# The third of four mixtures of experts, from all tokens through all experts to blocks of 32 token-expert pairs

## The diff under test

The third mixture works on pairs of a token and an expert. While the second mixture runs, the core counts its pairs for each expert, ranks them, and gives each a column: the first 32 pairs of each of the 8 experts go to that expert's own block, the rest to up to 12 overflow blocks of 32, each of which belongs to one expert found at run time. The 20 blocks make 5 quads of four blocks. A 0/1 matrix moves the token rows into their columns, the same matrix, weighted and transposed, adds the answers up for each token. The hidden layer of 1,024 is cut into 4 passes of 256, for each of which all 8 experts' weights (4 MB) stand in one of two sets. In each of the 4 x 5 quad steps, TensorE makes the up product of 4 blocks on its 4 column groups (weights of 256 columns moving), turns the hidden values and makes the down product the same way. For the overflow quads (3 of 5) VectorE and ScalarE copy the owner's weights, at an address from a register, into a two-deep ring: VectorE 5 and ScalarE 3 copies of 128x512 for each such quad. The weights of the third mixture are laid out by pass on the host; a set is refilled when all quads of its pass and all copies from it are done. The transposed tokens and the spread weights of this mixture are no longer made.

The diff, cut to its core:

```diff
+
+OVER = 6
+OVERS = 12
+QUADS = (E + OVERS) // GROUPS
+PAIR_SLOTS = QUADS * GROUPS * GROUP
+OVER_SLOTS = OVERS * GROUP
+PASSES = {2: 4}
+QUAD_ORDER = (0, 2, 1, 3, 4)
+PIECE, PIECE_UP = 1024, 512
+COPIES_UP = {"dve": (0, 1, 2), "act": (3,)}
+COPIES_DOWN = {"dve": (0, 1), "act": (2, 3)}
+TURN_STEP = 6
+COUNT_AT = 3
+AT_PLACE = 12
 LN_EXP = "natural_log_exp_and_others"
...
+def quad_steps(L):
+
+    return [(p, q) for p in range(PASSES[L]) for q in QUAD_ORDER]
+
+
+def overflow_steps(L):
+
+    return [n for n, (p, q) in enumerate(quad_steps(L)) if q >= 2]
...
     M.rot, M.rot_c, M.rot_s = [
         wide_values[0:KP, i * quarter:(i + 1) * quarter].rearrange("p (t d) -> p t d", t=NB * KT) for i in range(3)]
     M.squares = M.rot_s
+    M.up_ring = wide_values[:, 0:2 * GROUPS * PIECE_UP].rearrange("p (n g k h) -> p n g k h", n=2, g=GROUPS, k=KD)
+    dn_ring = wide_values[:, 2 * GROUPS * PIECE_UP:]
+    M.dn_ring = [[half.rearrange("p (g c d) -> p g c d", g=GROUPS, c=2) for half in (dn_ring, M.wset[n][:, 0:GROUPS * 2 * D])]
+                 for n in range(2)]
...
+def quad_weights(M, L, p, q, g):
+
+    if q < 2:
+        piece = M.pass_set[p % 2][:, (4 * q + g) * PIECE:(4 * q + g + 1) * PIECE]
+        return [part.rearrange("p (k h) -> p k h", k=2) for part in (piece[:, 0:PIECE_UP], piece[:, PIECE_UP:])]
+    half = overflow_steps(L).index(quad_steps(L).index((p, q))) % 2
+    return M.up_ring[:, half, g, :, :], M.dn_ring[L % 2][half][:, g, :, :]
+
+
+def wait_quad(eng, M, L, p, q):
+
+    if q == QUADS - 1:
+        eng.wait_ge(M.filled.sem, M.filled.at(f"an{L}.{p}"))
+    else:
+        eng.wait_ge(M.quad_done.sem, M.quad_done.at((L, p, q)))
+
...
-    if L < 3:
+    if L in PASSES:
+        p, half = divmod(e, 2)
+        wait_quad(eng, M, L, p, half)
+        for who in ("act", "dve"):
+            eng.wait_ge(M.dn_copied[who].sem, M.dn_copied[who].at((L, p, QUADS - 1)))
...
+    wait_quad(sp, M, 2, PASSES[2] - 1, QUADS - 1)
...
+    def gather(L):
+
+        pe.wait_ge(M.placed.sem, M.placed.at(L))
+        names = [n for n, _ in gather_units(L)]
+        for name in names:
+            free(name)
+        own = GROUPS * GROUP * 2
+
+        def products(b, k, name):
+            columns = M.places[:, b, 0:own] if name == names[0] else M.places[:, b, own:]
+            out = bank(M, name)[:, k * own:(k + 1) * own] if name == names[0] else bank(M, name)[:, 0:OVER_SLOTS]
+            return pe.matmul(out, M.xn[:, b, k * 128:(k + 1) * 128], columns,
+                             start=b == 0 and (name != names[0] or k == 0), stop=b == NB - 1,
+                             skip_group_check=name == names[0])
+
+        for b in range(NB):
+            pe.wait_ge(M.xn_ready.sem, M.xn_ready.at((f"f{L}", b)))
+            for k in range(KD):
+                op = products(b, k, names[0])
+            if b == NB - 1:
+                op.then_inc(M.filled.sem, M.filled.one(names[0]))
+            for k in range(KD):
+                op = products(b, k, names[1 + k])
+                if b == NB - 1:
+                    op.then_inc(M.filled.sem, M.filled.one(names[1 + k]))
+
+    def quad_up(L, p, q):
+        name = f"u{L}.{p}.{q}"
+        if q < 2:
+            wait_loaded(pe, M, L, 2 * p + q)
+        else:
+            for who in ("act", "dve"):
+                pe.wait_ge(M.up_copied[who].sem, M.up_copied[who].at((L, p, q)))
+        if p == 0:
+            for name_of, _ in gather_units(L)[0:1 if q < 2 else 3]:
+                empty(name_of)
+        weights = [quad_weights(M, L, p, q, g)[0] for g in range(GROUPS)]
+        fill(name, [(bank(M, name)[g * GROUP:(g + 1) * GROUP, 0:D],
+                     M.x_pairs[:, k, (GROUPS * q + g) * GROUP:(GROUPS * q + g + 1) * GROUP],
+                     weights[g][:, k, :], k == 0, k == KD - 1) for k in range(KD) for g in range(GROUPS)])
...
+    def quad_turn(L, i):
+        p, q = quad_steps(L)[i]
+        name = f"h{L}.{p}.{q}"
+        empty(f"u{L}.{p}.{q}")
+        turn(name, [(bank(M, name)[:, c * 128:(c + 1) * 128], M.hidden_q[:, i % 2, c * 128:(c + 1) * 128]) for c in range(2)])
+
+    def quad_down(L, i):
+        p, q = quad_steps(L)[i]
+        empty(f"h{L}.{p}.{q}")
+        last = q == QUADS - 1
+        if q >= 2:
+            for who in ("act", "dve"):
+                pe.wait_ge(M.dn_copied[who].sem, M.dn_copied[who].at((L, p, q)))
+        if last:
+            name = f"an{L}.{p}"
+            free(name)
+            out = bank(M, name)[:, 0:D]
+        else:
+            out = M.wide[:, q // 2, (q % 2) * D:(q % 2 + 1) * D]
+        for c in range(2):
+            for g in range(GROUPS):
+                w = quad_weights(M, L, p, q, g)[1]
+                op = pe.matmul(out[g * GROUP:(g + 1) * GROUP, :], M.hidden_qT[:, i % 2, c, g * GROUP:(g + 1) * GROUP], w[:, c, :],
+                               start=c == 0 and (last or p == 0 and q % 2 == 0),
+                               stop=c == 1 and (last or p == PASSES[L] - 1), skip_group_check=not last)
+        if last:
+            op.then_inc(M.filled.sem, M.filled.one(name))
+        else:
+            op.then_inc(M.quad_done.sem, M.quad_done.one((L, p, q)))
...
+    def scatter_quad(L, q, first, last):
+
+        who = answers_by(q)
+        pe.wait_ge(M.answers_kept[who].sem, M.answers_kept[who].at((L, q // 2 * 2)))
+        source = M.last_answers if q == QUADS - 1 else M.answers[:, q, :]
+        for b in range(NB):
+            name = f"y{L}.{b}"
+            op = pe.matmul(bank(M, name)[0:S, 0:D], M.placesT[:, b, q, :], source, start=first, stop=last)
+            if last:
+                op.then_inc(M.filled.sem, M.filled.one(name))
+
+    def mixture_of_quads(L):
+        steps = quad_steps(L)
+        n = len(steps)
+        gather(L)
+        for i in range(n + 1):
+            if i < n:
+                quad_up(L, *steps[i])
+            if 0 <= i - 1:
+                quad_turn(L, i - 1)
+            if 0 <= i - 2:
+                quad_down(L, i - 2)
+            if i == TURN_STEP:
+                turn_places(L)
+        for b in range(NB):
+            free(f"y{L}.{b}")
+            empty(f"sT{L}.{b}")
+        for q in range(2):
+            scatter_quad(L, q, q == 0, False)
+        quad_down(L, n - 1)
+        for q in range(2, QUADS):
+            scatter_quad(L, q, False, q == QUADS - 1)
+        after_mixture(L)
...
+    def copy_up(L, i):
+
+        p, q = quad_steps(L)[i]
+        d = overflow_steps(L).index(i)
+        if q == 2:
+            for half in range(2):
+                wait_loaded(act, M, L, 2 * p + half)
+        if d >= 2:
+            filled("u{}.{}.{}".format(L, *quad_steps(L)[overflow_steps(L)[d - 2]]))
+        for g in COPIES_UP["act"]:
+            start = M.owners[L][GROUPS * (q - 2) + g]
+            op = act.activation(M.up_ring[:, d % 2, g, :, :].rearrange("p k h -> p (k h)"),
+                                M.pass_set[p % 2][:, bass.ds(start, PIECE_UP)], ACT.Copy)
+        op.then_inc(M.up_copied["act"].sem, M.up_copied["act"].one((L, p, q)))
+
+    def copy_down(L, i):
+
+        p, q = quad_steps(L)[i]
+        d = overflow_steps(L).index(i)
+        if d >= 2:
+            wait_quad(act, M, L, *quad_steps(L)[overflow_steps(L)[d - 2]])
+        for g in COPIES_DOWN["act"]:
+            start = M.owners[L][GROUPS * (q - 2) + g]
+            op = act.activation(M.dn_ring[L % 2][d % 2][:, g, :, :].rearrange("p c d -> p (c d)"),
+                                M.pass_set[p % 2][:, bass.ds(start + PIECE_UP, PIECE - PIECE_UP)], ACT.Copy)
+        op.then_inc(M.dn_copied["act"].sem, M.dn_copied["act"].one((L, p, q)))
...
+    def mixture_of_quads(L):
+        steps, over = quad_steps(L), overflow_steps(L)
+        act.preload_act_table(ACT.Gelu)
+        copy_up(L, over[0])
+        s, o0, o1 = [n for n, _ in gather_units(L)]
+        own = GROUPS * GROUP * 2
+        keep(s, M.x_pairs[:, :, 0:own], bank(M, s).rearrange("p (k n) -> p k n", k=KD))
+        keep(o1, M.x_pairs[:, 1, own:], bank(M, o1)[:, 0:OVER_SLOTS])
+
+        for i, (p, q) in enumerate(steps):
+            name = f"u{L}.{p}.{q}"
+            keep(name, M.hidden_q[:, i % 2, :], bank(M, name)[:, 0:D], ACT.Gelu)
+            if i in over:
+                copy_down(L, i)
+            if i + 2 in over[1:]:
+                copy_up(L, i + 2)
+            if i == TURN_STEP:
+                for b in range(NB):
+                    name = f"sT{L}.{b}"
+                    keep(name, M.placesT[:, b, :, :], bank(M, name)[:, 0:QUADS * S].rearrange("p (q t) -> p q t", q=QUADS))
+        wait_quad(act, M, L, steps[-1][0], 1)
+        act.activation(M.answers[:, 0:2, :], M.wide[:, 0, :].rearrange("p (q d) -> p q d", q=2), ACT.Copy)\
+            .then_inc(M.answers_kept["act"].sem, M.answers_kept["act"].one((L, 0)))
+        act.preload_act_table_set(LN_EXP)
+        after_mixture(L)
...
+    def pick_given():
+
...
+    def place_pairs(L):
+
```

(164 more changed lines are left out.)

217 lines of the change are left out of this document (157 added, 60 removed).

## What the kernel has to compute

```python
def _L2_ffn_ref(x, scores, expert_weights, expert_indices, w1, w2, bias):
    SL, BS, HS, FF, E, TOPK = (512, 2, 256, 1024, 8, 2)
    sl, bs, hs = x.shape
    n_exp = w1.shape[0]
    top_k = expert_indices.shape[-1]
    xf = x.reshape(-1, hs)
    flat_idx = expert_indices.reshape(-1)
    flat_w = expert_weights.reshape(-1)
    order = jnp.argsort(flat_idx)
    tok = order // top_k
    tokens_per_expert = jnp.bincount(flat_idx, length=n_exp).astype(jnp.int32)
    xs = xf[tok]
    h = jax.nn.gelu(jax.lax.ragged_dot(xs, w1, tokens_per_expert), approximate=False)
    ys = jax.lax.ragged_dot(h, w2, tokens_per_expert)
    ys = ys * flat_w[order][:, None]
    out = jnp.zeros_like(xf).at[tok].add(ys)
    return out.reshape(sl, bs, hs) + bias
```

## The kernel as it stood

| | before |
| --- | --- |
| time, three runs | 591.97 us (590.18 to 592.43) |
| span of the profiled execution | 584.6 us on the slowest core |
| spans of the 8 cores | 578.7 to 584.6 us |
| mean granted TensorE clock | 0.937 to 0.944 |
| PE busy | 518.8 us, 89% |
| PEld busy | 452.3 us, 77% |
| DVE busy | 282.6 us, 48% |
| ACT busy | 223.7 us, 38% |
| POOL busy | 62.1 us, 11% |
| moved by DMA | 75.71 MB, 130 GB/s on average |
| chain that ended last | PE 76%, DVE 11%, ACT 6%, DMA 3%, issue 3% |

### Profiler output for the unedited kernel

One profiled execution on the slowest core, in us unless ns is written; L12 is line 12 of the kernel. 1 busy time (PEld: TensorE's weight loads), 2 busy tenths in 40 slices (PEclk: granted clock), 3 DMA queues, 4 the chain that ended last, 5 costly groups with the idle time before them and its releaser, 6 DMA issues.

```text
span 584.6 us, 9846 instructions; the slowest of 8 cores (578.7 to 584.6 us)
## 1 busy us (share of the span) xinstructions
PE 518.8 (89%) x3896; PEld 452.3 (77%) x3896; DVE 282.6 (48%) x666; ACT 223.7 (38%) x589; POOL 62.1 (11%) x49
## 2 busy tenths in 40 slices
PE   2999999879999989988999789939999999997695
PEld 2987877669999867767998667739999998775542
DVE  3768766444333677744123677352212115764522
ACT  3532545132212287842232376522112123775221
POOL 0400000500000092341000000060000000000000
PEclk9999999969999997997899799967999999999598
DMA  6621103852479920000479993000336999704071
GB/s 166 220 81 45 47 2 114 297 163 109 184 169 120 240 103 1 2 3 0 145 177 113 231 354 141 1 0 1 145 144 198 178 124 355 285 3 174 42 257 48
DMA packets 17717, 75.71 MB, mean 130 GB/s; under 512 B 3808, under 2 KB 11213, under 8 KB 12808
## 3 DMA queue, kind: packets, MB, share of 16 engines
q1 hardware_dynamic: 17672, 75.08, 47.2%
HBM read 66.00 MB, written 0.20 MB: 113 GB/s over the span
## 4 chain that ended last, share of the span: by engine, by line
PE 76%; DVE 11%; ACT 6%; DMA 3%; issue 3%; SPq 0%; DVEq 0%
PE ring L550 37%; PE wide L807 15%; PE ring L565 8%; PE wide L677 5%; PE wide L703 3%; PE wide L790 3%; DMA first_matrices<-in_experts 2%; PE wide L696 2%; ACT weights L1009 2%; DMA first_matrices<-in_wk 1%; DVE route_equal L1472 1%; PE ring L627 1%; DVE queries_or_hidden L1288 1%; ACT scores_kept L994 1%; DVE negmax L1280 1%
## 5 line engine op out<-in xcount | busy, mean ns | idle before, releaser
L1545 DVE TENSOR_TENSOR queries_or_hidden<-query_parts_or_active,attended_or_weights 128x400 f32<-128x400 f32 x48 | 27.5, 575 | 101.6 <-ACT query_parts_or_active L1100 67.3
L565 PE MATMUL ring<-ident,weights 100*121 100x100 f32 x384 | 66.3, 283 | 6.8 <-ACT weights L1009 5.8
L550 PE MATMUL ring<-xnT,first_matrices 128*128 128x200 f32 x352 | 67.0, 352 | 1.9 <-ACT attended_or_weights L1072 1.2
L550 PEld LDWEIGHTS ring<-xnT,first_matrices 128*128 128x128 f32 x352 | 64.7, 203 | 3.1 <-ACT attended_or_weights L1072 2.3
L565 PEld LDWEIGHTS ring<-ident,weights 100*121 100x121 f32 x384 | 54.2, 189 | 14.1 <-ACT weights L1009 11.1
L1288 DVE COPY queries_or_hidden<-ring 121x300 f32<-121x300 f32 x96 | 44.5, 464 | 25.3 <-PE ring L565 24.8
L550 PE MATMUL ring<-xnT,expert_slots 128*128 128x200 f32 x320 | 56.3, 333 | 0.0
L550 PEld LDWEIGHTS ring<-xnT,expert_slots 128*128 128x128 f32 x320 | 54.7, 191 | 0.0
L1280 DVE TENSOR_REDUCE negmax<-ring 100x1 f32<-100x361 f32 x96 | 48.8, 525 | 11.5 <-PE ring L550 11.2
L1009 ACT ACTIVATE weights<-scores_kept,negmax 100x361 f32<-100x361 f32 x64 | 38.0, 594 | 34.3 <-DVE negmax L1277 32.8
L807 PE MATMUL wide<-queries_or_hidden,first_matrices 128*128 128x200 f32 x256 | 48.2, 347 | 0.0
(11 more groups left out here) (215 smaller groups left out, 804.2 us busy)
## 6 DMA issues: line engine op xcount, KB each, us to landing
first_matrices<-in_experts SPq DMA_DIRECT2D x8, 2048.0 KB, 19.5
expert_slots<-in_experts SPq DMA_DIRECT2D x6, 2048.0 KB, 21.5
keys<-weights SPq DMA_DIRECT2D x48, 180.5 KB, 16.8
first_matrices<-in_experts SPq DMA_DIRECT2D x4, 1536.0 KB, 8.0
expert_slots<-in_experts SPq DMA_DIRECT2D x4, 1536.0 KB, 12.9
first_matrices<-in_experts SPq DMA_DIRECT2D x4, 1024.0 KB, 14.7
expert_slots<-in_experts SPq DMA_DIRECT2D x4, 1024.0 KB, 14.3
matrices<-in_matrices SPq DMA_DIRECT2D x3, 1280.0 KB, 17.7
```

The source lines that it names most:

```text
L550: op = pe.matmul(o, l, r, start=first, stop=last)
L565: op = pe.transpose(o, i, ident[0:rows, 0:rows])
L1545: dve.tensor_tensor(M.hidden[:, e % 2, 2 * u:2 * u + 2, :], a.rearrange("p (j t) -> p j t", j=2), M.weight_wide[:, e:e + 1, :].broadcast_t ...
```

## Measured

Run time went down by 5.2%.

The changed kernel took 560.75 us in the median of 4 runs (558.52 to 561.8), the kernel before 592.2 us in 4 (590.18 to 593.39): ratio 0.9477 with a 95% interval of 0.9441 to 0.9514, or 31.5 us less. The two profiled executions are 25.7 us apart (584.6 and 558.9 us).

What follows compares the result with a forecast made beforehand. TensorE was taken to bound the third mixture, whose terms summed to 69 us in place of 104, 35 us less. That gave 557 us, set at 560 us for hand-offs between four engines, range 549 to 575 us.

Steps and rivals of the forecast that it cites:

- Quad steps at the fourth mixture's price: Third mixture: 20 quad steps at 2.37 us each, as the fourth mixture already runs them, 47.4 us in all.
- Gather 4 us and scatter 5 us: Third mixture: estimated 4 us ahead of the steps with copies out of PSUM, 5 us for the scatter with its waits.
- Routing off the path: Routing moves into the second mixture and the attention, with 3 us allowed there, register loads included.
- The copies as a limit: Third mixture's passes: VectorE, about 12.5 us against TensorE's 11.9, can just become the limit; 4 us added, GpSimd's key work included.
- Weights of the later passes: Third mixture: 4.2 MB take 11 to 13 us to land, with some 11 us available; 4 us added for the third pass.
- Key transfers queued behind: Third mixture: the key transfers that queue behind the weights add 2 us.

## Looking back

### Why the prediction was right, and where its terms were off

The main cause. The third mixture became short because it works on 640 columns of token-expert pairs (20 blocks of 32) instead of 1,600 (8 experts by 200 tokens), and because its products of 32 rows run four at a time on TensorE's column groups. A quad step takes 2.26 us; with the same products, all written to one column group, it took 7.39 us, and the stretch from the gather to the next layer's context product grew from 76.3 us (median of the cores) to 158.2 us. Before the change, the corresponding work took 105 us from the last normalised token on; it is now 75.7 us, so blocks of 32 alone, without the column groups, would have been slower than before. That 29.3 us is nearly the whole of the 31.5 us that the median fell. The Trainium skill, "TensorEngine Tiling (Array Packing)", section "Theoretical Speedup", promises up to 4x for a small dimension of 32 or less; the trace agrees: 3.54 us against 1.00 us for an up product (3.5x), 3.48 against 0.89 us for a down product (3.9x).

The forecast of 560 us with 549 to 575 us held: 560.75 us. The sum behind it was less good than its result. It had the third mixture and its routing at 69 us in place of 104, 35 us less. Point by point:

- Quad steps at the fourth mixture's price, 47.4 us for 20. Right: steps free of waits run at 2.23 to 2.45 us. With the key transfers, GpSimd's key work and the weights of the last two passes cut to a sixteenth or less, the whole stretch took 56.8 us on every core, 9.4 us above 47.4, where the prediction had 9 for the gather and the scatter.
- Gather 4 us and scatter 5 us. About right: 3.2 us from the last normalised token to the first up product, and 5.6 us from the first scatter product (457.61 us) to the context product.
- Routing off the path for 3 us. Right in size: the second mixture, from its last normalised token to the first one of the next layer, took 65.3 us in the median of the cores where it took 62.3 us before. The loads of the registers made its last copy on VectorE 1.25 us later than its twin on ScalarE (323.12 against 321.87 us), and the counting products took 0.65 us of TensorE; the rest of the 3.0 us is not traced. The next layer's attention got no longer, 63.9 against 64.3 us.
- The copies as a limit, 0.68 us each by a copy out of PSUM. The term was mis-sized in both directions. (Its own 10.2 us and five times 0.42 us make 12.3 us, not 12.5.) Away from GpSimd a copy from SBUF to SBUF takes 0.36 us, so that VectorE is busy 14.4 of 21.4 us and never the limit; steps with copies of 8 columns were no shorter. Beside GpSimd's key work five copies took 6.64 us, TensorE stood still for 4.7 us on every core, and ran slowly behind it: the next up product took 1.94 us instead of 1.07. The prediction had 4 us for all this; it cost about 7. That it is waiting for GpSimd and not work is shown twice: with the key work cut to 8 columns the wait vanished, and with the copies cut to 8 columns one of them still took 2.77 us, nearly the whole of the 2.93 us of the GpSimd instruction beside it. In the Trainium skill, "SBUF — State Buffer", section "Who interferes with whom", a copy of the vector engine in a two-port mode and GpSimd share a pair of ports, which the one that issues first takes for its whole instruction while the other blocks; the trace agrees: 2.77 us for a copy that takes 0.16 us alone.
- Weights of the later passes, 4 us. Too low: the copies that need them could start 16.1 and 20.0 us after the loads were issued, not 11 to 13, and TensorE waited before passes three and four for 4.9 to 7.2 us in sum on the cores. With these weights cut to 8 partitions both waits were gone. With the copies cut to 8 columns they stayed.
- Key transfers queued behind, 2 us. The step failed: the prediction had them as a delay by queueing, and the main mechanism was another. They stop TensorE inside one up product, 7 instructions before and 9 behind, for 1.9 to 4.6 us on seven of eight cores. The stop grew to 6.15 us on four cores when the weights were cut and the key transfers had the queue, fell to 1.3 us and nothing when the key transfers were cut to an eighth, and was gone when they were cut to 8 columns. The waits for weights, which I had also put down to the key transfers before the runs, are theirs for the smaller part at most: of 4.9 to 7.2 us, 3.3 to 4.4 us stayed with the keys at 8 columns.

Together the four waits are 15.4 us on the slowest core, and TensorE ran at a lower clock for some microseconds behind three of them. The stretch without them is 56.8 us, so waits and slow clock cost some 20 us of the 76.3; the prediction had allowed 10. What the profiled stretch and the routing give is 29.3 - 3 = 26 us saved, not the 35 of the sum.

That the forecast came out within 1 us of the median is luck in part, for two things outside the terms: the point was set 3 us above the sum, and the medians of the runs are 31.5 us apart where the profiled executions are 25.7 us apart. The times of the changed kernel are 2.2 to 2.3 us above the span of their longest core; by the same measure the profiled execution of the kernel before, with its span of 584.6 us, took some 587 us (an estimate), 5 us less than the median of 592.2 us. Between the profiled executions the account is 29.3 us gained in the stretch, 3.1 us lost in the second mixture, 3.6 us lost ahead of it, 0.4 us gained in the attention between and 2.6 us behind. The 3.6 us are not the work of the change: in the run with GpSimd's key work and the key transfers cut to 8 columns, whose program is the same up to there, four cores reached that place at 255.8 to 257.1 us, as the kernel before did (254.0 to 257.3 us), while the profiled changed kernel was there at 256.0 to 260.7 us. On the slowest core its granted clock was 0.89 over 110 to 193 us, against 0.94 before. The 2.6 us behind the stretch were not traced.

### What to carry to other kernels

When a matmul's stationary side has only 32 useful columns, give four of them a column group each: here the same up products took 1.0 us instead of 3.5, and the change would have lost some 50 us without it. When TensorE's work in a stage shrinks, read every helper again that was hidden before: who works beside the vector engine's copies, how many microseconds after its issue a 4 MB refill lands, and what else stands on the DMA queues. With such work cut, the stretch here fell from 76.3 to 56.8 us, so it may pay to move it ahead of the stage or behind it; no run here tried that. Read single instructions and not means: of three copies beside GpSimd one took all the time.

### What the runs showed of the hardware

**A stop in the middle of a product.** TensorE stopped between two matmuls of one accumulation, where the program has no wait. In the changed kernel the DMA record of that moment, for 448.2 to 450.5 us of core 3, by queue (packets, MB, share of 16 engines):

```profile
q1 hardware_dynamic: 231, 0.30, 104.8%
q8 instruction: 1, 0.02, 4.6%
```

One packet of an instruction queue is read inside this stop, with the data queue filling the engines. On the other cores it is not always inside: on four it began up to 1.2 us before the stop. What does not change is its distance from the end. On the seven cores with the stop, TensorE went on 2.9 to 3.5 us after the packet had begun, whether the stop lasted 1.9 or 4.6 us; with the weights cut it was 3.4 to 3.8 us on all eight cores, behind stops of 6.0 to 6.15 us. On the one core without the stop the packet came at 438.15 us, 3.65 us before that core began the same product, at 441.80 us. So TensorE was waiting for a block of its instructions, by the place of the packet in all these traces; no run delayed the block by itself. That the key transfers make it late is shown by the runs: the stop was gone with them at 8 columns and at most 1.3 us with them at an eighth, and 6.15 us with hardly anything else on the queue. The Trainium skill, "Runtime: NRT & Kernel Launch", section "Instruction fetch mechanics", says that instructions come in blocks of 16 KiB over the engine's own DMA queue and that the cost of crossing a block is mostly hidden. The packet of 0.02 MB fits; hidden it was not, with up to 6.15 us.

**A copy beside GpSimd.** In the changed kernel three copies of VectorE, begun while a GpSimd instruction ran, took 1.31, 1.60 and 3.13 us and each ended 0.3 us behind that instruction; right afterwards copies of the same size took 0.36 us from start to start. With 8 columns instead of 512 such a copy took 2.77 us. So its length was that of what was left of GpSimd's instruction and not that of its data.

**Clock behind a wait.** The granted clock was 0.78 over 395.3 to 400.0 us, while TensorE stood still in the first wait, and 0.89 over the 21 us after it. The up product right behind the wait took 1.94 us, at the lower of the two levels (1.2 GHz), against 1.07 us at the higher. Behind the third wait, of 3.25 us, the next up product took 1.07 us, so not every wait of some microseconds had this cost.
